# A graph attention layer on one core: the last scaling and the output in two parts with one head on ScalarE, and the weights' rounding moved ahead of a wait

## The chip, the cores and the metric

One core of one Trainium2 chip (trn2) runs the kernel. The time is the device time of one execution in microseconds (us), from the first to the last instruction and what lies around them. VectorE is DVE in the rows, ScalarE is ACT, TensorE is PE (its weight loads PEld), GpSimd is POOL, and SyncE, which here only issues DMAs, is SP. A name with a q behind it (SPq) is the sequencer or queue of that engine.

## The reference, cut to what matters

6,250 nodes with 64 features and 200,000 edges (src, dst), given in the order of dst; float32 throughout. `row` is src, `col` is dst:

```python
h = relu(layernorm(x))
e = concat(h[row], h[col])                                   # per edge, 128 features
g1 = lrelu(einsum('ef,hgf->heg', e, gate_w1))                # 4 heads, 64 hidden
alpha = lrelu(einsum('heg,hog->heo', g1, gate_w2))
a = node_vec[col] * exp(alpha)
rowsum = segment_sum(a, row)
inv = 1.0 / rowsum + 1e-16
m1 = lrelu(einsum('ef,hgf->heg', e, msg_w1))                 # 4 heads, 128 hidden
beta = lrelu(einsum('heg,hog->heo', m1, msg_w2))             # 64 per head
out = x + mean over heads of segment_sum(a * inv[row] * beta, row)
```

The kernel takes `inv` out of the sum over edges: it sums a * beta and a per node, and divides once per node at the end. That last step is where most of the change lies.

## The kernel before, in words

The nodes are in BLOCKS = 49 blocks of 128; the last holds LAST = 106. The sums lie in the tile `acc`, 128 partitions x 50 blocks x 261 float32: four heads of 64 weighed values, four sums of weights and a count. `x` stays in `xs` (128 x 49 x 64) and the output is built in `xc` of the same shape.

The work has three stages.

**The prologue** (0 to 402 us) sorts the edges by source block. VectorE does a bitonic merge sort on the tile `key` (128 x 1664, two copies), with steps of min and max (L681, L682, and L694, L695 where a merge begins) along the free axis. For the other axis TensorE transposes 13 pieces of 128x128 into PSUM (function `turn` of the tensor block, L1055 to L1066) and ScalarE copies them back (`turned`, L481 to L485), in four banks: three of 512 columns and one of 128. Beside the sort, ScalarE counts the edges of each block with 49 Sign activations (L474, each adding 1 to s_sign). VectorE waits for all of them at L794, makes counts (L795 to L797, s_count); TensorE adds them over the partitions (L1051, L1052, s_total); VectorE waits at L805 and works out how many padding keys each block needs (L806 to L814, s_padkey); SP sends these into the key tile by a DMA (L331), after which TensorE may transpose the fourth bank of the first turn (L1060). VectorE then works out which block each group belongs to (L816 to L819, s_past).

The weights are prepared in between. `lin`, the linear share of the leaky ReLUs, is scaled out of PSUM at L803, after TensorE's matmuls (s_lin), between the two waits L794 and L805. Five instructions at L820 to L824 split `lin` and the second layer's weights into high and low float16 halves; the last adds to s_wcopy. They stand behind L819 and ahead of the first merge of the first turn (`merge_step` with turn 0, which waits per part for ScalarE's copies, L838: part 1 for bank 0, part 2 for bank 1, part 3, columns 1024 to 1663, for banks 2 and 3). s_wcopy is waited for by TensorE at L1071, after its 13 transposes of turn 0 and ahead of two matmuls for the block numbers (L1074) and turn 1, and by SP at L341, ahead of eight small DMAs (L344 to L347).

**The loop** (about 425 to 4071 us) goes over 832 groups of 256 edges, six in flight, on all engines.

**The end** (from L1003). VectorE makes `inv` (L1008 to L1013: 128 x 49 x 4). Then it runs eight instructions over all 49 blocks, each 128 x 3136: four that multiply a head by its `inv` (L1016), two that add heads (L1018), one that adds these into `xc` (L1020), and one that scales by the mean and adds `xs` (L1021, s_final). Each waits for the one before (`link`). SP waits for s_final and sends 48 blocks in one DMA (L380), then the last 106 rows (L382); each row of a node is a piece of 256 bytes. The kernel ends when both have landed (L383).

Of the kernel before, what the change touches and what calls it, by code (L numbers as in the profile page):

```python
# [10 lines left out]
ALU = mybir.AluOpType  # L11
ACT = mybir.ActivationFunctionType
# [3 lines left out]
P = 128  # L16
NEG_SLOPE = 0.2
# [26 lines left out]
def gnn_preln_kernel(nc, x, src, dst, node_vec, gate_w1, gate_w2, msg_w1, msg_w2, out):  # L44
    N, D = x.shape
    E = src.shape[0]
    HEADS, G_HID, _ = msg_w1.shape
# [3 lines left out]
    BLOCKS = -(-N // P)  # L51
# [15 lines left out]
    VALS = HEADS * D  # L67
# [13 lines left out]
    with ExitStack() as ctx:  # L81
        def sb(name, shape, dt):
            return ctx.enter_context(nc.sbuf_tensor(name, shape, dt))

        def ps(name, shape, dt=F32):
            return ctx.enter_context(nc.psum_tensor(name, shape, dt))

        def sem(name):
            return ctx.enter_context(nc.semaphore(name))
# [11 lines left out]
        xs = sb("xs", [P, BLOCKS, D], F32)  # L101
        xc = sb("xc", [P, BLOCKS, D], F32)
# [12 lines left out]
        w2t = sb("w2t", [P, VALS + 2 * HEADS], F32)  # L115
        w2_hi = sb("w2_hi", [P, VALS + 2 * HEADS], F16)
        w2_lo = sb("w2_lo", [P, VALS + 2 * HEADS], F16)
        lin = sb("lin", [P, VALS + HEADS], F32)
        lin_hi = sb("lin_hi", [P, VALS + HEADS], F16)
        lin_src = sb("lin_src", [P, VALS + HEADS], F16)  # L120
        lin_dst = sb("lin_dst", [P, VALS + HEADS], F16)
        lin_lo = sb("lin_lo", [P, VALS + HEADS], F16)
# [13 lines left out]
        acc = sb("acc", [P, BUCKETS, VROW], F32)  # L136
# [53 lines left out]
        inv = key[0][:, 0:3 * BLOCKS * HEADS].rearrange("p (k b h) -> p k b h", b=BLOCKS, h=HEADS)  # L190
# [4 lines left out]
        ps_b = ps("ps_b", [P, TILES, 512])  # L195
# [33 lines left out]
        s_wcopy = sem("s_wcopy")  # L229
        s_lin = sem("s_lin")  # L230
# [39 lines left out]
        s_seg = sem("s_seg")  # L270
        s_acc = sem("s_acc")
        s_clear = sem("s_clear")
        s_final = sem("s_final")
        s_out = sem("s_out")

# [14 lines left out]
            TURNED_TO.append((TURNED_TO[-1] + PHASES_ROW + 1) % 2)  # L290
        TURNS = len(TURNED_TO)
        FINAL = ((0, PART), (PART, T))

        LAST_STEP = TILES.bit_length() - 1

# [11 lines left out]
        def _(sp):  # L307
# [68 lines left out]
            for g in TAIL:  # L376
                load(g, g % SLOTS)

            sp.wait_ge(s_final, 1)
            sp.dma_start(out[0:(BLOCKS - 1) * P, :].rearrange("(b p) d -> p b d", p=P),  # L380
                         xc[:, 0:BLOCKS - 1, :]).then_inc(s_out, 16)
            sp.dma_start(out[(BLOCKS - 1) * P:N, :], xc[0:LAST, BLOCKS - 1, :]).then_inc(s_out, 16)  # L382
            sp.wait_ge(s_out, 32)  # L383

        @block.gpsimd
        def _(pool):
# [51 lines left out]
            def step(i, u):  # L438
                g = index(i, u)
                if not (fixed(g) and g + SLOTS - 1 >= GROUPS):  # L440
                    gather(g + SLOTS - 1, (u - 1) % SLOTS)
                if not (fixed(g) and g + SLOTS >= GROUPS):
                    stage_index(g + SLOTS, i + 1, u)
                weigh(g, u % 2)
# [5 lines left out]
            for g in HEAD:  # L450
                step(0, g)
            pool.wait_ge(s_sdst, len(FINAL))
            with pool.Fori(1, LOOPS) as i:
# [6 lines left out]
        def _(act):  # L460
# [146 lines left out]
            exponentials(GROUPS - 1, 1)  # L607
            high(GROUPS - 1, 1)

        @block.vector  # L610
        def _(dve):
            chain = [0]

            def link(ins):
                chain[0] += 1
                ins.then_inc(s_v, 1)
                dve.wait_ge(s_v, chain[0])
# [30 lines left out]
            for sign in range(2):  # L648
                mine = [k.rearrange("p (c two) -> p c two", two=2)[:, :, sign] for k in (key_i[0], key_i[1])]
                last = dve.tensor_scalar(mine[0], mine[1], PLACE_BIT, KEY_BASE if sign else -KEY_BASE,  # L650
                                         ALU.logical_shift_left, ALU.bitwise_or)
# [6 lines left out]
            def settle():  # L658
                dve.wait_ge(s_cmp, compared[0])
# [89 lines left out]
            for c in range(2):  # L749
                last = dve.tensor_scalar(w1[:, c, :], w1[:, c, :], gate_size[:, c:c + 1], 1.0 - NEG_SLOPE,  # L750
                                         ALU.mult, ALU.mult)
# [10 lines left out]
            for n, w in enumerate(weight_sets):  # L762
                dve.tensor_reduce(w_low[:, n:n + 1], w, AX.X, ALU.min)
                last = dve.tensor_reduce(w_top[:, n:n + 1], w, AX.X, ALU.max)
# [22 lines left out]
            pw = power[:, :].bitcast(F32)  # L787
            for c in range(PAIRS):
# [2 lines left out]
                                         w1_hi[:, 2 * c:2 * c + 2, :], ALU.mult, ALU.subtract)  # L791


            dve.wait_ge(s_sign, BLOCKS)  # L794
            link(dve.tensor_tensor(count[:, :], sign_sum[:, 0:BLOCKS], sign_sum[:, 1:BUCKETS], ALU.subtract))  # L795
            link(dve.tensor_scalar(count[:, :], count[:, :], 0.5, None, ALU.mult))
            dve.tensor_copy(count_q[:, PAD_ROW:PAD_ROW + 2 * BLOCKS].rearrange("p (b h) -> p b h", h=2),  # L797
                            count[:, :].unsqueeze(2).to_broadcast([P, BLOCKS, 2])).then_inc(s_count, 1)

            dve.wait_ge(s_lin, 1)  # L800
            for n, (a, b, slope) in enumerate(((0, VALS, NEG_SLOPE),
                                               (VALS, VALS + HEADS, NEG_SLOPE / (1.0 - NEG_SLOPE)))):
                link(dve.tensor_scalar(lin[:, a:b], ps_b[:, 1, a:b], pw[:, 2 + n:3 + n], slope, ALU.mult, ALU.mult))  # L803

            dve.wait_ge(s_total, 1)  # L805
            link(dve.tensor_scalar(grp_i[:, :], ps_s_bank[:, 0:BUCKETS], float(GROUP - 1), None, ALU.add))  # L806
            link(dve.tensor_scalar(grp_i[:, :], grp_i[:, :], GROUP.bit_length() - 1, None, ALU.logical_shift_right))
# [9 lines left out]
            link(dve.tensor_tensor(ends[:, :], ends[:, :], ident[:, 0:BLOCKS], ALU.mult))  # L817
            link(dve.tensor_reduce(end_col[:, :], ends[:, :], AX.X, ALU.add))
            dve.tensor_scalar(iota_group[:, :], iota_group[:, :], end_col[:, 0:1], None, ALU.is_ge).then_inc(s_past, 1)  # L819
            link(dve.tensor_copy(lin_hi[:, :], lin[:, :]))  # L820
            dve.tensor_tensor(lin_lo[:, :], lin[:, :], lin_hi[:, :], ALU.subtract)
            link(dve.tensor_scalar(w2t[:, 0:VALS], w2t[:, 0:VALS], pw[:, 1:2], 1.0 - NEG_SLOPE, ALU.mult, ALU.mult))
            link(dve.tensor_copy(w2_hi[:, :], w2t[:, :]))
            dve.tensor_tensor(w2_lo[:, :], w2t[:, :], w2_hi[:, :], ALU.subtract).then_inc(s_wcopy, 1)  # L824

            def merge_step(k, first, d, turn=None, leaves=False):

# [35 lines left out]
            for t in range(1, PHASES_COL):  # L863
# [11 lines left out]
                if t == 1:  # L875

                    dve.wait_ge(s_blkp, 1)
                    for half in range(2):
                        last = dve.tensor_copy(blk_row[:, half * GROUPS // 2:(half + 1) * GROUPS // 2], ps_blk[half])
# [7 lines left out]
            settle()  # L887
            for a, z in FINAL:
                compare_done(step_merge(k, a, z, 1 << LAST_STEP))
# [113 lines left out]
            mean = stat[:, 0, 0:1]  # L1003
# [7 lines left out]
                                   ALU.add))  # L1011
            link(dve.reciprocal(inv[:, 1, :, :], inv[:, 0, :, :]))
            link(dve.tensor_scalar(inv[:, 2, :, :], inv[:, 1, :, :], 1e-16, None, ALU.add))  # L1013
            for h in range(HEADS):
                part = acc[:, 0:BLOCKS, h * D:(h + 1) * D]
                link(dve.tensor_tensor(part, part, inv[:, 2, :, h:h + 1].to_broadcast([P, BLOCKS, D]), ALU.mult))  # L1016
            for h in (0, 2):
                link(dve.tensor_tensor(acc[:, 0:BLOCKS, h * D:(h + 1) * D], acc[:, 0:BLOCKS, h * D:(h + 1) * D],  # L1018
                                       acc[:, 0:BLOCKS, (h + 1) * D:(h + 2) * D], ALU.add))
            link(dve.tensor_tensor(xc[:, :, :], acc[:, 0:BLOCKS, 0:D], acc[:, 0:BLOCKS, 2 * D:3 * D], ALU.add))  # L1020
            dve.scalar_tensor_tensor(xc[:, :, :].rearrange("p b d -> p (b d)"),  # L1021
                                     xc[:, :, :].rearrange("p b d -> p (b d)"),
                                     mean, xs[:, :, :].rearrange("p b d -> p (b d)"),
                                     ALU.mult, ALU.add).then_inc(s_final, 1)

        @block.tensor
        def _(pe):
# [52 lines left out]
            for bank in range(KEY_BANKS):  # L1080
                if bank < len(FINAL):
                    pe.wait_ge(s_splace, bank + 1)
# [125 lines left out]
```

## Time and profile before

| what | us |
|---|---|
| median of 3 runs | 4115.54 |
| lowest and highest of them | 4112.49, 4115.93 |
| the profiled execution's own time | 4113.6 |
| its span, first to last instruction | 4111.8 |
| mean granted TensorE clock | 0.959 |

The busy shares over the span are PE 90%, PEld 80%, DVE 93%, ACT 86%, POOL 71%. They are means over three stages with different limits, and the change touches only some 30 us at the end and some 25 us of the prologue. So it is read there, by the timeline of each engine: start, duration, engine, line, operation, what is written and read, shapes, how many, and in brackets how long the engine was idle before it and what ended that. Durations of neighbouring instructions overlap a little: the cost of one in a chain is the distance between two starts.

### The profile page before, as it was taken

To read this page: it belongs to the slowest core of one execution; us is meant where nothing else is said; L and a number is where in the kernel's file an instruction comes from. 1 tells how busy PE (TensorE), PEld (TensorE's weight loads), DVE (VectorE), ACT (ScalarE), POOL (GpSimd) and SP (SyncE) were. 2 spreads that over 40 slices of the span, in tenths; PEclk is the share of its full clock that TensorE was granted. 3 is DMA by queue.
4 is the path that set the end of the run, shared out by engine and by line. 5 is a ranking of instruction groups with operands and counts; after the bars stand their busy time and mean duration, and the time that the engine had idled before them with its cause. 6 is when DMAs were issued, how large, how long until landed. Compare 5 with 4: busy or idle time off the path is not lost.

```text
span 4111.8 us, 165600 instructions
## 1 busy us (share of the span) xinstructions
PE 3717.4 (90%) x52731; PEld 3300.9 (80%) x52731; DVE 3819.7 (93%) x8147; ACT 3529.5 (86%) x7926; POOL 2921.8 (71%) x3344
## 2 busy tenths in 40 slices
PE   1211999999999999999999999999999999999995
PEld 0211888888888888888888888888888888888884
DVE  8998899999999999999999999999999999999998
ACT  8422899999999999999999999999999999999994
POOL 0000787878787887878787887878787878878783
PEclk9555999999999999999999999999999999999997
DMA  1030222222221222222222122222221222212232
GB/s 37 0 34 7 46 38 37 38 37 38 38 38 38 38 38 37 38 37 38 37 38 38 38 38 37 38 38 38 37 38 37 38 37 38 38 38 38 38 38 28
DMA packets 324385, 147.40 MB, mean 36 GB/s; under 512 B 187705, under 2 KB 297474, under 8 KB 324354
## 3 DMA queue, kind: packets, MB, share of 16 engines
q1 hardware_dynamic: 270786, 91.55, 10.3%
q0 software_dynamic: 53248, 55.48, 10.1%
q8 instruction: 13, 0.21, 0.0%
q14 instruction: 18, 0.15, 0.0%
q10 hardware_dynamic: 320, 0.00, 0.0%
HBM read 140.92 MB, written 5.33 MB: 36 GB/s over the span
## 4 chain that ended last, share of the span: by engine, by line
issue 34%; POOL 26%; ACT 21%; DVE 10%; PE 6%; ACTq 1%; DVEq 1%; POOLq 1%; DMA 0%; SPq 0%
POOL vals L433 17%; ACT hid_hi L550 9%; POOL rows L426 9%; ACT feat L557 6%; ACT feat L554 3%; DVE key L681 3%; DVE vals L926 3%; DVE key L682 2%; ACTq L549 1%; PE ps_a L1064 1%; ACT hid_lo L474 1%; ACT place_t L474 1%; POOL idx L417 1%; PE ps_a L1107 1%; PE ps_b L1126 1%
## 5 line engine op out<-in xcount | busy, mean ns | idle before, releaser
L426 POOL DMA_INDIRECT rows<-node_d,idx x1664 | 1884.6, 1133 | 401.2 <-issue 280.1
L908 DVE SCALAR_TENSOR_TENSOR hid_lo<-ps_a,hid_hi 128x512 f16<-128x512 f32 x2496 | 1633.7, 685 | 203.6 <-ACT hid_hi L550 189.9
L550 ACT ACTIVATE hid_hi<-ps_a 128x512 f16<-128x512 f32 x2496 | 1389.7, 593 | 22.4 <-PE ps_a L1109 1.4
L1107 PE MATMUL ps_a<-feat,w_src 128*128 128x256 f16 x4992 | 1374.9, 275 | 7.1 <-DVE hid_lo L908 7.0
L1108 PE MATMUL ps_a<-feat,w_dst 128*128 128x256 f16 x4992 | 1361.7, 273 | 0.0
L1109 PE MATMUL ps_a<-feat,w_lo 128*128 128x256 f16 x4992 | 1361.6, 273 | 0.0
L433 POOL TENSOR_TENSOR vals<-beta,vals 128x512 f32<-128x512 f32 x832 | 870.1, 1046 | 344.5 <-DVE vals L926 337.5
L565 ACT ACTIVATE vals_hi<-vals 128x524 fp32r<-128x524 f32 x832 | 532.9, 641 | 276.1 <-POOL vals L433 276.0
L1117 PE MATMUL ps_b<-w_hi,hid_lo 128*128 128x64 f16 x6656 | 668.2, 193 | 0.0
L1116 PE MATMUL ps_b<-w_lo,hid_hi 128*128 128x64 f16 x6656 | 667.5, 193 | 0.0
L1115 PE MATMUL ps_b<-w_hi,hid_hi 128*128 128x64 f16 x6656 | 666.8, 192 | 0.0
L1107 PEld LDWEIGHTS ps_a<-feat,w_src 128*128 128x128 f16 x4992 | 483.3, 97 | 192.0 <-DVE hid_lo L908 9.9
L557 ACT ACTIVATE feat<-ps_x 64x256 f16<-64x256 f32 x1664 | 616.8, 371 | 9.9
L1117 PEld LDWEIGHTS ps_b<-w_hi,hid_lo 128*128 128x128 f16 x6656 | 588.4, 98 | 0.0
L1116 PEld LDWEIGHTS ps_b<-w_lo,hid_hi 128*128 128x128 f16 x6656 | 587.8, 98 | 0.0
L935 DVE TENSOR_TENSOR vals_lo<-vals,vals_hi 128x524 fp32r<-128x524 f32 x832 | 580.9, 698 | 4.4 <-ACT vals_hi L565 4.1
L1115 PEld LDWEIGHTS ps_b<-w_hi,hid_hi 128*128 128x128 f16 x6656 | 584.3, 97 | 0.0
L951 DVE TENSOR_TENSOR beta<-ps_b,scaled 128x520 f32<-128x520 f32 x832 | 573.1, 689 | 1.7 <-ACT scaled L592 1.7
L1109 PEld LDWEIGHTS ps_a<-feat,w_lo 128*128 128x128 f16 x4992 | 488.8, 98 | 57.8
L1153 PE MATMUL ps_s<-vals_hi,leave 128*128 128x262 f32 x1664 | 508.2, 326 | 5.9 <-DVE vals_lo L935 3.3
L1108 PEld LDWEIGHTS ps_a<-feat,w_dst 128*128 128x128 f16 x4992 | 489.8, 98 | 28.8
L592 ACT ACTIVATE scaled<-ps_b 128x520 f32<-128x520 f32 x832 | 510.6, 614 | 2.7 <-PE ps_b L1117 2.7
(190 smaller groups left out, 7408.8 us busy)
## 6 DMA issues: line engine op xcount, KB each, us to landing
place_bc<-place_d SPq DMA_DIRECT2D x832, 64.0 KB
rows<-node_d,idx POOLq DMA_INDIRECT x1664, 2.7
hblk<-hsrc_d SPq DMA_DIRECT2D x832, 32.0 KB
node_d<-node SPq DMA_DIRECT2D x1, 1625.0 KB, 21.5
hsrc_d<-node SPq DMA_DIRECT2D x2, 800.0 KB, 21.2
out_dram<-xc SPq DMA_DIRECT2D x1, 1536.0 KB
splace<-in_src_dram SPq DMA_DIRECT2D x1, 768.0 KB
sdst<-in_dst_dram SPq DMA_DIRECT2D x1, 768.0 KB
```

The costliest lines, as they stand in the source:

```text
L426: pool.indirect_dma_start(out=rows[:, u, t, :], out_offset=None, in_=node_d, in_offset=bass.IndirectOffsetOnAxis(ap=idx[:, u, t:t + 1], ax ...
L433: pool.tensor_tensor(vals[:, s, :, 0:VALS].rearrange("p t (h d) -> p t h d", d=D), beta[:, s, :, 0:VALS].rearrange("p t (h d) -> p t h d", ...
L550: act.activation(hid_hi[:, s, c, :, :], ps_a[c][:, :, :], ACT.Relu).then_inc(s_hids, 1)
L557: last = act.activation(feat[half, s, 2, :], ps_x[half, part, :], ACT.Copy)
L908: dve.scalar_tensor_tensor(hid_lo[:, s, c, :, :].rearrange("p a g -> p (a g)"), ps_a_flat[c], 0.0, hid_hi[:, s, c, :, :].rearrange("p a g ...
L935: dve.tensor_tensor(vals_lo[:, s, :, :], vals[:, s, :, :], vals_hi[:, s, :, :].bitcast(F32), ALU.subtract).then_inc(s_vals, 1)
L1107: pe.matmul(o, w1_src[:, 2 * c + k, :], feat[:, f, 0, :], start=True, stop=False)
L1108: pe.matmul(o, w1_dst[:, 2 * c + k, :], feat[:, f, 1, :], start=False, stop=False)
L1109: last = pe.matmul(o, w1_lo[:, 2 * c + k, :], feat[:, f, 2, :], start=False, stop=True)
L1115: pe.matmul(o, x_hi, hi[:, a:b], start=False, stop=False, skip_group_check=True)
L1116: pe.matmul(o, x_hi, lo[:, a:b], start=False, stop=False, skip_group_check=True)
L1117: return pe.matmul(o, x_lo, hi[:, a:b], start=False, stop=stop, skip_group_check=True)
```

## The change

The end works on the blocks in two parts, ENDS = blocks 0 to 31 and 32 to 48, all steps for the first part and then for the second. SP sends the first part's blocks when they are ready, the second's (32 to 47) later, then the 106 rows. The multiplication of head 3 goes to ScalarE: 49 activations of 128x64, one for each block (each has its own scale per partition), which start when `inv` is there (s_inv) and add to s_head after block 31 and block 48; VectorE waits for s_head ahead of the first addition that reads head 3. In the prologue the wait for s_lin, the scaling of `lin` and the five splitting instructions move ahead of the wait for s_sign.

```diff
+        ENDS = ((0, BLOCKS * 2 // 3), (BLOCKS * 2 // 3, BLOCKS))
@@ sync
-            sp.wait_ge(s_final, 1)
-            sp.dma_start(out[0:(BLOCKS - 1) * P, :].rearrange("(b p) d -> p b d", p=P),
-                         xc[:, 0:BLOCKS - 1, :]).then_inc(s_out, 16)
+            for n, (a, z) in enumerate(ENDS):
+                whole = min(z, BLOCKS - 1)
+                sp.wait_ge(s_final, n + 1)
+                sp.dma_start(out[a * P:whole * P, :].rearrange("(b p) d -> p b d", p=P),
+                             xc[:, a:whole, :]).then_inc(s_out, 16)
             sp.dma_start(out[(BLOCKS - 1) * P:N, :], xc[0:LAST, BLOCKS - 1, :]).then_inc(s_out, 16)
-            sp.wait_ge(s_out, 32)
+            sp.wait_ge(s_out, 16 * (len(ENDS) + 1))
@@ scalar
+            act.wait_ge(s_inv, 1)
+            for a, z in ENDS:
+                for b in range(a, z):
+                    own = acc[:, b, (HEADS - 1) * D:HEADS * D]
+                    last = act.activation(own, own, ACT.Copy, scale=inv[:, 2, b, HEADS - 1:HEADS])
+                last.then_inc(s_head, 1)
@@ vector, prologue: these lines now stand ahead of dve.wait_ge(s_sign, BLOCKS)
+            dve.wait_ge(s_lin, 1)
+            for n, (a, b, slope) in enumerate(((0, VALS, NEG_SLOPE),
+                                               (VALS, VALS + HEADS, NEG_SLOPE / (1.0 - NEG_SLOPE)))):
+                link(dve.tensor_scalar(lin[:, a:b], ps_b[:, 1, a:b], pw[:, 2 + n:3 + n], slope, ALU.mult, ALU.mult))
+            link(dve.tensor_copy(lin_hi[:, :], lin[:, :]))
+            dve.tensor_tensor(lin_lo[:, :], lin[:, :], lin_hi[:, :], ALU.subtract)
+            link(dve.tensor_scalar(w2t[:, 0:VALS], w2t[:, 0:VALS], pw[:, 1:2], 1.0 - NEG_SLOPE, ALU.mult, ALU.mult))
+            link(dve.tensor_copy(w2_hi[:, :], w2t[:, :]))
+            dve.tensor_tensor(w2_lo[:, :], w2t[:, :], w2_hi[:, :], ALU.subtract).then_inc(s_wcopy, 1)
@@ vector, end
-            for h in range(HEADS):
-                part = acc[:, 0:BLOCKS, h * D:(h + 1) * D]
-                link(dve.tensor_tensor(part, part, inv[:, 2, :, h:h + 1].to_broadcast([P, BLOCKS, D]), ALU.mult))
-            for h in (0, 2):
-                link(dve.tensor_tensor(acc[:, 0:BLOCKS, h * D:(h + 1) * D], acc[:, 0:BLOCKS, h * D:(h + 1) * D],
-                                       acc[:, 0:BLOCKS, (h + 1) * D:(h + 2) * D], ALU.add))
-            link(dve.tensor_tensor(xc[:, :, :], acc[:, 0:BLOCKS, 0:D], acc[:, 0:BLOCKS, 2 * D:3 * D], ALU.add))
-            dve.scalar_tensor_tensor(xc[:, :, :].rearrange("p b d -> p (b d)"),
-                                     xc[:, :, :].rearrange("p b d -> p (b d)"),
-                                     mean, xs[:, :, :].rearrange("p b d -> p (b d)"),
-                                     ALU.mult, ALU.add).then_inc(s_final, 1)
+            dve.sem_inc(s_inv, 1)
+            for n, (a, z) in enumerate(ENDS):
+                def head(h):
+                    return acc[:, a:z, h * D:(h + 1) * D]
+                for h in range(HEADS - 1):
+                    link(dve.tensor_tensor(head(h), head(h), inv[:, 2, a:z, h:h + 1].to_broadcast([P, z - a, D]), ALU.mult))
+                link(dve.tensor_tensor(head(0), head(0), head(1), ALU.add))
+                dve.wait_ge(s_head, n + 1)
+                link(dve.tensor_tensor(head(2), head(2), head(3), ALU.add))
+                link(dve.tensor_tensor(xc[:, a:z, :], head(0), head(2), ALU.add))
+                dve.scalar_tensor_tensor(xc[:, a:z, :].rearrange("p b d -> p (b d)"),
+                                         xc[:, a:z, :].rearrange("p b d -> p (b d)"),
+                                         mean, xs[:, a:z, :].rearrange("p b d -> p (b d)"),
+                                         ALU.mult, ALU.add).then_inc(s_final, 1)
```

## Rows read from the trace of the kernel before

**Rows 1.** The page: span of the profiled execution.
```profile
span 4111.8 us, 165600 instructions
```
**Rows 2.** The timeline of DVE, the end of the kernel; start us, us first.
```profile
4073.92 0.26 DVE L1013 TENSOR_SCALAR key<-key 128x196 f32<-128x196 f32 x1
4074.22 13.80 DVE L1016 TENSOR_TENSOR acc<-acc,key 128x3136 f32<-128x3136 f32 x4
4088.06 6.88 DVE L1018 TENSOR_TENSOR acc<-acc 128x3136 f32<-128x3136 f32 x2
4094.97 3.42 DVE L1020 TENSOR_TENSOR xc<-acc 128x3136 f32<-128x3136 f32 x1
4098.44 3.48 DVE L1021 SCALAR_TENSOR_TENSOR xc<-xc,stat,xs 128x3136 f32<-128x3136 f32 x1
```
**Rows 3.** The timeline of SP's queue behind them.
```profile
4101.95 0.41 SPq L380 DMA_DIRECT2D out_dram<-xc  x1
4102.40 6.38 SPq L382 DMA_DIRECT2D out_dram<-xc  x1
```
**Rows 4.** Busy time by stretch, the transfer: engines, granted clock, DMA share, GB/s.
```profile
4103.00:4108.00 5.00, 0.00 (x0) 0.00 (x0) 0.00 (x0) 0.00 (x0) 0.00 (x0) 0.50 0.96 218
...
4110.00:4111.00 1.00, 0.00 (x0) 0.00 (x0) 0.00 (x0) 0.00 (x0) 0.00 (x0) 0.50 0.30 64
```
**Rows 5.** The timeline of DVE in the prologue, around the moved instructions.
```profile
79.55 0.48 DVE L790 SCALAR_TENSOR_TENSOR w_lo<-ps_e,power,w_hi 128x256 f16<-128x256 f32 x1
91.09 0.21 DVE L795 TENSOR_TENSOR count<-sign_sum 128x49 f32<-128x49 f32 x1 [11.06 <-ACT hid_lo L474]
...
91.74 0.73 DVE L803 TENSOR_SCALAR lin<-ps_b,power 128x256 f32<-128x256 f32 x2
93.00 0.21 DVE L806 TENSOR_SCALAR grp_i<-ps_s 128x50 int32<-128x50 f32 x1 [0.53 <-PE ps_s L1052]
...
96.21 0.29 DVE L820 CAST lin_hi<-lin 128x260 f16<-128x260 f32 x1
...
97.94 0.38 DVE L694 SCALAR_TENSOR_TENSOR key<-key 128x128 f32<-128x128 f32 x1
...
100.30 0.44 DVE L694 SCALAR_TENSOR_TENSOR key<-key 128x160 f32<-128x160 f32 x1
...
103.43 0.43 DVE L681 TENSOR_TENSOR key<-key 128x256 f32<-128x256 f32 x1 [1.63 <-ACT key L485]
```
**Rows 6.** The timeline of PE in the same stretch.
```profile
51.03 0.96 PE L1045 MATMUL ps_b<-w2t,w 128*128 128x4 f32 x4
...
99.24 0.48 PE L1064 MATMUL ps_b<-ident,key 128*128 128x128 f32 x1 [3.68 <-DMA key<-pad_key]
...
102.16 1.48 PE L1064 MATMUL ps_a<-ident,key 128*128 128x128 f32 x12
```
**Rows 7.** The timeline of ACT in the same stretch: copies of turned keys.
```profile
99.75 0.28 ACT L485 ACTIVATE key<-ps_b 128x128 f32<-128x128 f32 x1 [3.56 <-PE ps_b L1064]
102.80 1.57 ACT L485 ACTIVATE key<-ps_a 128x512 f32<-128x512 f32 x3 [2.77 <-PE ps_a L1064]
```
**Rows 8.** Timelines of DVE and ACT elsewhere: instructions near the new ones.
```profile
105.70 1.02 DVE L681 TENSOR_TENSOR key<-key 128x832 f32<-128x832 f32 x1
...
8.05 1.89 DVE L647 SCALAR_TENSOR_TENSOR key<-blk_i,splace 128x1664 int32<-128x1664 int32 x1 [0.15 <-DVE blk_i L645]
...
173.63 0.35 ACT L497 ACTIVATE acc<-xs,stat 128x64 f32<-128x64 f32 x1
173.87 0.20 ACT L497 ACTIVATION_READ_ACCUMULATOR acc<-xs,stat 128x1 f32 x1
...
229.42 8.05 ACT L507 ACTIVATE acc<-xs,stat 128x64 f32<-128x64 f32 x24
```
**Rows 9.** Busy time by stretch: DVE merges with ACT busy, and with ACT idle.
```profile
105.70:109.70 4.00, 0.00 (x0) 0.00 (x0) 3.93 (x5) 4.00 (x36) 0.00 (x0) 0.90 0.00 2
281.66:285.65 3.99, 0.00 (x0) 0.00 (x0) 3.92 (x5) 0.00 (x0) 0.00 (x0) 0.50 1.39 74
```

More of the change, by code:

```diff
@@ L272, in gnn_preln_kernel @@
         s_clear = sem("s_clear")
+        s_inv = sem("s_inv")
+        s_head = sem("s_head")
         s_final = sem("s_final")
@@ L798, in _ @@
                             count[:, :].unsqueeze(2).to_broadcast([P, BLOCKS, 2])).then_inc(s_count, 1)
[L800 to L803, printed above, removed]
             dve.wait_ge(s_total, 1)
@@ L819, in _ @@
             dve.tensor_scalar(iota_group[:, :], iota_group[:, :], end_col[:, 0:1], None, ALU.is_ge).then_inc(s_past, 1)
[L820 to L824, printed above, removed]
             def merge_step(k, first, d, turn=None, leaves=False):
```

## The prediction, made before the change was run

> **What bounds the kernel now.** Start with the sizes. The span is 4111.8 us [rows 1], the profiled execution took 4113.6 us. The loop in the middle is untouched by the diff, and its code is neither moved nor resized, so I give it the same time. What is left is two short stretches, each read by the timeline of its engines.
>
> The end first, as everything in it is in series. After the last small step of `inv` [rows 2] VectorE runs eight large instructions from 4074.22 to 4101.92 us: 27.70 us in which no other engine works. The reader is to see that the starts are 3.46 us apart while one lasts 3.42 us, so a chained instruction costs its duration and 0.036 us. Then SP issues the output [rows 3], from 4101.95 us. The transfer runs at a steady 218 GB/s [rows 4], so the 1.60 MB (6,250 rows of 256 bytes) take 7.34 us; from the end of L1021 to the end of the span are 9.88 us, so 2.54 us are there whatever the size: the issue, a start, the short second transfer with its lower rate, the last line of [rows 4], and the landing.
>
> The prologue second. VectorE is done with the weights at 80.03 us and sits idle for 11.06 us, until ScalarE's last Sign [rows 5]. The seven moved instructions lie behind that: two of them (0.73 us, L803) just before another wait of 0.53 us for TensorE's totals, five (from 96.21 to 97.94, 1.73 us) ahead of the merge of turn 0. The reader should not stop at the 11.06 us, but follow what VectorE meets next: TensorE got the fourth bank's padding keys at 99.24 us, its wait put down to that DMA [rows 6]; ScalarE's copy of that bank is done at 100.03 [rows 7]; after two matmuls for the block numbers TensorE begins turn 1 at 102.16; ScalarE copies at 102.80; and VectorE, which has finished its merge, waits 1.63 us for that copy, until 103.43 [rows 5].
>
> **The change, part by part.**
>
> *Fewer and shorter passes on VectorE.* I need the duration of two forms that the trace does not have, 128x2048 (32 blocks) and 128x1088 (17). Two rows of the same operation fix a line: 3.42 us at 3136 elements [rows 2] and 1.02 us at 832 [rows 8] give 1.041 ns an element and 0.16 us fixed. With the 0.036 us of the chain, 2048 elements cost 2.33 us and 1088 cost 1.33 us; L1021's form is 0.06 us longer [rows 2]. Each part has six plain ones and one of L1021's form. Part one is 6 x 2.33 + 2.39 = 16.3 us, part two 6 x 1.33 + 1.39 = 9.4 us, together 25.7 against 27.7: a gain of **2.0 us**. (One pass over 3136 columns is saved, 3.27 us, and six more instructions cost 0.20 us each.)
>
> *Small additions.* A semaphore added to by VectorE's sequencer (s_inv) has its like ahead of L647, where the gap was 0.15 us instead of 0.04 [rows 8]: 0.13 us. The two waits on s_head, when they are already met, I take at 0.03 us each, the gap of a chained wait; bounds 0 and 0.15 each. Loss **0.2 us**.
>
> *Head 3 on ScalarE.* 49 activations of 128x64 with one operand per partition. Nearest is L497, the same size with one such operand: it gives way to the next instruction after 0.24 us [rows 8]. L507, with two such operands, ran 24 in 8.05 us, 0.335 us each. I take 0.24, as the new form has one. ScalarE has been idle since its last `vals_hi`, so it starts on s_inv at about 4074.35 us and has 32 done after 7.7 us, at 4082.0; VectorE wants them after three products and one addition, 4 x 2.33 = 9.3 us, at 4083.7. All 49 are done at 4086.1, and part two asks at about 4096. So the cost is **0**, with 1.7 us of cover. If it were 0.335 us each, 32 would take 10.7 us and VectorE would wait 1.4 us once, in part one; part two stays covered. A faster ScalarE gains nothing, so the bounds are 0 and 1.4 us of loss. Queued behind VectorE's wait on s_head are two additions and the final step of the part, and SP's issue behind these.
>
> *The first output transfer.* s_final reaches 1 at about 4074.2 + 0.13 + 16.3 = 4090.7 us. 32 blocks are 4,096 rows, 1.049 MB, at 218 GB/s 4.81 us [rows 4]: gone by about 4096, long before part two ends at 4074.22 + 25.9 = 4100.1 us. What remains behind it is 0.55 MB, 2.53 us, and the fixed 2.54 us. SP has nothing else in its queue there. The small last transfer was held in issue for 6.38 us behind the large one [rows 3], and is now held behind a third of that, which is inside the 2.53 us. A gain of **4.8 us**; it can't be more, as only these bytes leave earlier. From below: if the added DMA made the last ones pay a second start and landing, all of the 2.54 us above would be there twice, and 2.3 us were left.
>
> A page speaks for such a cost. The Trainium skill, DMA: Bandwidth & Descriptors, section Anatomy of one DMA, puts some 2 us of fixed setup and completion on each transfer; paid in series by the added one, an estimate from that page, it would leave 4.6 us of the whole gain instead of 6.6. I go by the overlap, because the two transfers of before were both inside 9.88 us with one such remainder [rows 1 to 4], and the first part's landing is waited for by nobody until the end.
>
> *The moved weights' work.* Its inputs are there: TensorE finished its matmuls for `lin` at 51.99 us [rows 6], and the seven instructions, 2.5 us by their own rows, fit between 80.03 and 91.09 us [rows 5]. What goes behind: L803 leaves the stretch before the totals, but VectorE then waits for TensorE from 91.8 instead of 92.5, until the same 93.00. That is 0, and with it L806 to L819 and the padding keys' DMA stay where they are. The five splits leave, so the merge of turn 0 starts at 96.21 instead of 97.94. Its first two parts take 2.36 us [rows 5], so it is at part three at 98.57 and not at 100.30; there it needs ScalarE's copy of the fourth bank, which ends at 100.03 as before [rows 7]. So part three begins about 0.25 us earlier and ends at 101.55, and then turn 1's first copy is awaited until 103.43, since TensorE's order (fourth bank at 99.24, block numbers, turn 1 at 102.16) is set by the DMA and not by VectorE. s_wcopy comes earlier, but TensorE reached that wait at 99.5, when it had been met since 98.0; and SP's wait on it stands behind its waits for s_posn and s_node, which end far later. No DMA and nothing of GpSimd's is passed. I take **0**, bounds 0 and 1.7 us of gain; a loss is excluded as long as the 11.06 us cover stands. Without that cover it would be moved for nothing.
>
> **Sum.** 2.0 - 0.2 + 4.8 + 0 = 6.6 us, so the span goes to 4105.2 and the execution to 4107.0 us. The median of the runs shown lies 1.9 us above the profiled execution; I carry that over: **4108.9 us**. That is 0.16% less. About 0.2%, 8.2 us, is what a measurement of this kernel can tell from no change (its three runs lie 3.4 us apart), so a change that does all it says is still likely to be called the same.
>
> **The rivals.**
>
> *The sort gains as well.* If VectorE were the engine that sets turn 0 (the profile's waits put to another releaser, or the padding keys' DMA landing earlier than its row says), the 1.73 us would come on top: 8.3 us, 4107.2 us. Against it is the 1.63 us of idle time right behind the merge, and the 3.68 us that TensorE waited for the DMA [rows 5, 6]: both would have to be used up first. 12%.
>
> *The end gives less.* ScalarE at L507's rate costs 1.4 us, a second fixed cost of the transfer 2 to 2.5 us: a gain of 2.7 to 5.2 us, 4110.3 to 4112.8 us. For it is that no row has this form of activation; against it rows 8 for the former and the two overlapping transfers [rows 3, 4] for the latter. 12%.
>
> *Slower: the two engines hinder each other in `acc`.* Both now read and write one tile for the 11.8 us of ScalarE's work. If VectorE's passes were stretched there, a factor of 1.56 takes the 6.6 us back and from there it is slower; at 2.3 it loses 15 us and ends at 4117.3 us or more. Against it: VectorE's merges take 3.93 us busy in 4.00 with ScalarE full of small activations, and 3.92 in 3.99 with ScalarE idle [rows 9]. Nothing in the profile speaks for it but that none of these shared a tile. 6%.
>
> That the change doesn't do what it says would here be a first transfer that is not early: 1.8 us gained, 4113.7 us. The order of SP's queue excludes it almost wholly; it is counted within the 12% before.
>
> **How the numbers follow.** My forecast has 70%. Of it, a gain of 6.6 us read with the spread of the runs is over 8.2 us in somewhat less than a quarter of cases: 16% faster, 54% the same. The first rival is two thirds faster (8% and 4%), the second the same (12%), the third nearly all slower (5% and 1%). Sums: 24% faster, 71% the same, 5% slower. The range: its low end is the first rival less the 3.4 us by which runs differ, 4104; its high end the second rival's 4112.8 us, 4113. Beyond it lie the third rival and the outermost tails.
>
> **What would show it.** Seven VectorE instructions of about 2.29 us and seven of about 1.29 us, no idle time over 0.2 us between them; 49 activations 0.24 us apart, from 4074.35 on; an issue at about 4090.7 us and the next at about 4100.1, the span ending 5.1 us after that. In the prologue the idle time before L795 shrinks by 2.5 us, a wait for ScalarE's copy of the fourth bank appears in the merge, and the merge behind turn 1's copies still begins at about 103.4 us. I am wrong if that last one comes earlier, if VectorE waits on s_head, if its passes are longer while ScalarE works, or if more than 5.6 us follow the last issue.

## The result, and the profile after

The changed kernel took 4109.71 us (median of 20 runs, 4106.74 to 4111.03), the kernel before 4116.63 us beside it (20 runs, 4112.49 to 4119.47): a ratio of 0.9982, 95% interval 0.9976 to 0.9988. The medians lie 6.9 us or 0.17% apart, inside the bound of 0.2% that the prediction gave for what can be told in so long a kernel, though the interval is clear of 1. Forecast were 6.6 us less and 4108.9 us. The profiled execution took 4106.74 us, with a span of 4105.0 us against 4111.8 [rows 1].

The end first. This is VectorE's timeline in the changed kernel, to be held against [rows 2]:

```profile
4073.97 0.26 DVE L1028 TENSOR_SCALAR key<-key 128x196 f32<-128x196 f32 x1
4074.38 6.94 DVE L1034 TENSOR_TENSOR acc<-acc,key 128x2048 f32<-128x2048 f32 x3
4081.36 2.29 DVE L1035 TENSOR_TENSOR acc<-acc 128x2048 f32<-128x2048 f32 x1
4083.68 2.29 DVE L1037 TENSOR_TENSOR acc<-acc 128x2048 f32<-128x2048 f32 x1
...
4088.34 2.35 DVE L1039 SCALAR_TENSOR_TENSOR xc<-xc,stat,xs 128x2048 f32<-128x2048 f32 x1
4090.60 3.94 DVE L1034 TENSOR_TENSOR acc<-acc,key 128x1088 f32<-128x1088 f32 x3
...
4098.56 1.35 DVE L1039 SCALAR_TENSOR_TENSOR xc<-xc,stat,xs 128x1088 f32<-128x1088 f32 x1
```

And this is ScalarE's line in it, then SP's queue, to be held against [rows 3], from timelines of the same execution; the last one begins later and shows the second large DMA by itself:

```profile
4074.33 11.81 ACT L621 ACTIVATE acc<-acc,key 128x64 f32<-128x64 f32 x49 [5.44 <-DVEq L1029]
```
```profile
4090.72 9.60 SPq L386 DMA_DIRECT2D out_dram<-xc  x2
4100.36 1.02 SPq L388 DMA_DIRECT2D out_dram<-xc  x1
```
```profile
4099.93 0.38 SPq L386 DMA_DIRECT2D out_dram<-xc  x1
```

What to see: 49 activations in 11.81 us, 0.24 us each, begun 0.05 us ahead of VectorE's first product. No bracket stands in VectorE's rows, so it never waited for s_head: from L1035 to L1037, the place of that wait, are 2.32 us, as between its other passes. The first DMA goes out at 4090.72 us, the second at 4099.93, and from the end of VectorE's work (4099.91 us) to the end of the span are 5.1 us where it had been 9.88. The busy time by stretch of the changed kernel (columns as in [rows 4]) shows the second transfer at the rate of before, the first one over by 4096 us but for a rest (its start lies in the first row, hence the 187), and VectorE at work beside it, in passes of 1.29 us as worked out from its line:

```profile
4091.00:4096.00 5.00, 0.00 (x0) 0.00 (x0) 4.86 (x5) 0.00 (x0) 0.00 (x0) 0.50 0.82 187
4096.00:4100.00 4.00, 0.00 (x0) 0.00 (x0) 3.84 (x3) 0.00 (x0) 0.00 (x0) 0.50 0.13 29
4101.00:4103.00 2.00, 0.00 (x0) 0.00 (x0) 0.00 (x0) 0.00 (x0) 0.00 (x0) 0.50 0.97 221
```

The prologue. VectorE's timeline, against [rows 5]:

```profile
82.15 0.43 DVE L817 TENSOR_TENSOR w_lo<-w2t,w_hi 128x264 f16<-128x264 f32 x1
91.13 0.21 DVE L821 TENSOR_TENSOR count<-sign_sum 128x49 f32<-128x49 f32 x1 [8.54 <-ACT hid_lo L480]
...
92.96 0.21 DVE L826 TENSOR_SCALAR grp_i<-ps_s 128x50 int32<-128x50 f32 x1 [1.10 <-PE ps_s L1070]
...
100.02 0.45 DVE L708 SCALAR_TENSOR_TENSOR key<-key 128x160 f32<-128x160 f32 x1 [1.43 <-ACT key L491]
...
103.97 0.43 DVE L695 TENSOR_TENSOR key<-key 128x256 f32<-128x256 f32 x1 [2.44 <-ACT key L491]
...
106.67 1.02 DVE L695 TENSOR_TENSOR key<-key 128x832 f32<-128x832 f32 x1
```

And TensorE's, against [rows 6]:

```profile
99.20 0.48 PE L1082 MATMUL ps_b<-ident,key 128*128 128x128 f32 x1 [3.62 <-DMA key<-pad_key]
99.47 1.60 PE L1092 MATMUL ps_x<-iota_group,steps 128*128 128x416 f32 x2
100.86 1.59 PE L1092 MATMUL ps_e<-iota_group,steps 128*128 128x416 f32 x2
102.24 2.67 PE L1082 MATMUL ps_a<-ident,key 128*128 128x128 f32 x12
```

Of the 2.5 us that left the places behind the wait, 2.3 are found again as idle time: 0.57 us more ahead of L826, a new wait of 1.43 us in the merge, and 0.81 us more behind it, less the 0.5 us of these by which turn 1's first copy came later. So no gain, as forecast. But the merge behind turn 1 began at 103.97 us and not at the forecast 103.4, and the first step over all 1664 columns at 106.67 us, where it had been 105.70 [rows 8]: almost 1 us lost. Turn 1's twelve transposes took 2.67 us and not 1.48 [rows 6], and VectorE's merge waits for the copies behind them. Whether the change did that is asked of the runs below.

**Where the time went, by stage.** The stages are: up to GpSimd's first copy of indices (402.45 us before, 403.43 after, from its timeline); from there to the last small step of the inverse (to 4073.92 and 4073.97); from there to the end of the span. Before: 402.4, 3671.5 and 37.9 us. After: 403.4, 3670.5 and 31.0 us. The end gave 6.85 us, the prologue took 1.0 us, and the loop, whose code did not change, was 0.9 us shorter.

### The profile page after: what moved, and what is told of

It reads as the page before. It is cut to its first block, busy times and chain, and to the rows that moved or that the text cites. A ratio compares the mean times of both kernels' runs of the same rounds, so it can differ in the third digit from the quotient of the medians.

```text
span 4105.0 us, 165658 instructions
## 1 busy us (share of the span) xinstructions
PE 3716.7 (91%) x52731; PEld 3305.0 (81%) x52731; DVE 3817.9 (93%) x8153; ACT 3541.7 (86%) x7975; POOL 2917.3 (71%) x3344
## 4 chain that ended last, share of the span: by engine, by line
issue 34%; POOL 26%; ACT 21%; DVE 10%; PE 6%; ACTq 1%; DVEq 1%; POOLq 1%; DMA 0%; SPq 0%
POOL vals L439 17%; ACT hid_hi L556 9%; POOL rows L432 9%; ACT feat L563 6%; ACT feat L560 3%; DVE key L695 3%; DVE vals L941 3%; DVE key L696 2%; ACTq L555 1%; PE ps_a L1082 1%; ACT hid_lo L480 1%; ACT place_t L480 1%; PE ps_a L1125 1%; POOL idx L423 1%; PE ps_a L1126 1%
```

## The experiments

The loop was between 3669.2 and 3673.8 us in the twelve profiled executions of this study, so the ratio of a kernel says less about its end than its profile does. "The end" below is the stretch from the start of the last small step of the inverse to the end of the span: 37.88 us before, 31.03 us after. "The first full step" is the start of the first 128x832 step of the sort behind turn 1: 105.70 and 106.67 us.

**The end alone** (e1_end_only): the changed kernel with the weights' work back in its two old places.

> The end in two parts with head 3 on ScalarE, the prologue as before. My theory (the end gives all of the gain, the prologue's move gives nothing): the stretch from the start of the last small step of the inverse to the end of the span is 31.0 us as in the changed kernel (37.9 in the kernel before), the ratio is 0.9983 to 0.9985, some 6.8 us less. The rival that the move in the prologue gives 1.7 us: this kernel is that much slower than the changed one. Turn 1 of the sort (13 transposes of 1.48 us in all with the clock granted in full before, at the lower level after the change): if the clock there depends on the move, this kernel has it granted as the kernel before and VectorE goes on at 103.4 us; if it is chance, it can be either.

Measured: ratio 0.9984 (0.9975 to 0.9993), and the end 31.02 us. The end gives the whole gain. Turn 1's transposes took 2.63 us and the first full step began at 106.66 us, though the prologue is that of the kernel before; so a loss of this size comes without the move too.

**The prologue alone** (e2_prologue_only): the kernel before with the moved lines.

```diff
+            dve.wait_ge(s_lin, 1)
...
+            dve.tensor_tensor(w2_lo[:, :], w2t[:, :], w2_hi[:, :], ALU.subtract).then_inc(s_wcopy, 1)
+
             dve.wait_ge(s_sign, BLOCKS)
...
-            dve.tensor_tensor(w2_lo[:, :], w2t[:, :], w2_hi[:, :], ALU.subtract).then_inc(s_wcopy, 1)
```

> The weights' work ahead of the wait for the counts, the end as before. My theory: no gain, ratio 0.9995 to 1.0005; the idle time ahead of the counts falls from 11.06 to 8.5 us, and VectorE goes on behind turn 1 at 103.4 us, or at 104.0 where TensorE's transposes of turn 1 run at the lower clock. Rival (VectorE sets the pace there): 1.7 us less, ratio 0.9996, and VectorE behind turn 1 at 101.7 us. Rival (the move itself brings the lower clock to turn 1): 1 us more, ratio 1.0002, and GpSimd's first index copy at 403.4 us instead of 402.4.

Measured: ratio 0.9998 (0.9989 to 1.0007); idle ahead of the counts 8.57 us; VectorE behind turn 1 at 103.65 us, the transposes 1.75 us, the first full step at 105.92 us. GpSimd's first copy was at 402.45 us, as in the kernel before. No gain, and nearly no loss. An effect of 1.7 us (0.0004) is within the interval of the ratio, so this rests on the trace.

**One part instead of two** (e3_one_part_scalar) and **all heads on VectorE** (e4_two_parts_vector): the two halves of the change in the end, each without the other.

```diff
-        ENDS = ((0, BLOCKS * 2 // 3), (BLOCKS * 2 // 3, BLOCKS))
+        ENDS = ((0, BLOCKS),)
```

> The changed kernel, but the end in one part: all 49 blocks in each of VectorE's instructions, one large output transfer, head 3 on ScalarE. My theory: seven passes of 3.46 us, the wait for ScalarE covered by 4 passes of 13.8 us against 11.8 us of activations, so the stretch from the last small step to the end is 37.9 - 3.46 + 0.2 = 34.6 us. If the two engines hindered each other, VectorE's passes would be longer than 3.42 us while ScalarE works.

```diff
-                for h in range(HEADS - 1):
+                for h in range(HEADS):
...
-                dve.wait_ge(s_head, n + 1)
```

> The changed kernel, but with all four heads scaled on VectorE (no activations in the end): two parts, two large transfers. My theory: 16 instructions, 8 of about 2.3 and 8 of about 1.3 us, 29.1 us in all against 27.7 in one part, and 4.8 us of transfer hidden, so the stretch from the last small step to the end is 34.5 us: the split alone gives 3.4 us, ScalarE's head another 3.5. If each transfer had its own fixed cost in series, the split would give about 1.3 us: 36.6 us.

Measured, both against the kernel before: ratio 0.9992 (0.9982 to 1.0002) each; the end 34.59 and 34.57 us. Neither half would be told from noise by its ratio here; the profile gives 3.29 us for ScalarE's head alone and 3.31 us for the split alone, and with both 6.85. Of the 0.25 us that the two sizes lack of this, 0.20 are one instruction: the split alone adds eight instructions, with the head gone to ScalarE it adds seven. From the timeline of the first of them:

```profile
4077.52 10.35 DVE L1034 TENSOR_TENSOR acc<-acc,key 128x3136 f32<-128x3136 f32 x3
4087.90 3.42 DVE L1035 TENSOR_TENSOR acc<-acc 128x3136 f32<-128x3136 f32 x1
4091.36 3.42 DVE L1037 TENSOR_TENSOR acc<-acc 128x3136 f32<-128x3136 f32 x1
```

ScalarE's 11.81 us lie beside the first of these rows and part of the second, in the same tile, and the passes are 3.46 us apart as in [rows 2]: 10.38 us for three. ScalarE's activations were 0.24 us apart there too, as those of L497 [rows 8]. The third rival, two engines hindering each other in `acc`, is out.

**A second operand per activation** (e5_two_operands): what the cover of s_head is worth.

```diff
-                    last = act.activation(own, own, ACT.Copy, scale=inv[:, 2, b, HEADS - 1:HEADS])
+                    last = act.activation(own, own, ACT.Identity, scale=inv[:, 2, b, HEADS - 1:HEADS], bias=zero[:, 0:1])
```

> The changed kernel with ScalarE's 49 activations as Identity with a zero bias read per partition, so with two operands per partition instead of one. If their number sets the cost, as the 0.24 us of the form with one and the 0.335 us of the form with two in the prologue say, the activations are 0.335 us apart, 32 take 10.7 us, VectorE waits on s_head for 1.4 to 1.5 us in part one and not in part two, and the stretch from the last small step to the end is 31.0 + 1.4 = 32.4 us. If the cost has another cause (the Relu of that row), they stay 0.24 us apart and the end stays at 31.0 us.

Measured: the end 32.41 us; ratio 0.9984 (0.9973 to 0.9995). ScalarE's line and VectorE's around the wait, from two timelines of this kernel:

```profile
4075.45 16.34 ACT L621 ACTIVATE acc<-acc,zero,key 128x64 f32<-128x64 f32 x49 [5.44 <-DVEq L1029]
```
```profile
4082.48 2.29 DVE L1035 TENSOR_TENSOR acc<-acc 128x2048 f32<-128x2048 f32 x1
4086.26 2.29 DVE L1037 TENSOR_TENSOR acc<-acc 128x2048 f32<-128x2048 f32 x1 [1.49 <-ACT acc L621]
```

0.333 us each instead of 0.241, and the wait is 1.49 us, in part one only. The edit changes two things, the function (Identity for Copy) and the number of operands read per partition. The rows of other functions speak for the number: a Square with one such operand gave way after 0.24 us (L497), a Relu with two after 0.335 (L507) [rows 8], and a Copy with none after 0.14, by these rows of the kernel before:

```profile
104.41 0.28 ACT L491 ACTIVATE acc<-xs 128x64 f32<-128x64 f32 x1
104.55 0.22 ACT L491 ACTIVATION_READ_ACCUMULATOR acc<-xs 128x1 f32 x1
```

So the price goes with the number of operands over four functions; one function with one and with two was not run. The Trainium skill, ScalarE: Activation LUTs, section What ACT_TABLE_LOAD costs, says that each such operand adds some 93 ns to an activation. Between these two runs it was 92 ns.

**Another split** (e6_split_38): 38 and 11 blocks instead of 32 and 17.

```diff
+        ENDS = ((0, 38), (38, BLOCKS))
```

> The changed kernel with the parts 0 to 37 and 38 to 48 instead of 0 to 31 and 32 to 48. VectorE's total stays 25.5 us. Part one is issued at about 19.2 us after the inverse instead of 16.4, its 1.25 MB take 5.7 us and end when part two is ready; what is left is 10 blocks, 0.33 MB, 1.5 us instead of 2.4. My theory: 0.9 us less, 30.1 us from the last small step to the end. If a transfer behind another pays a start of its own that the longer cover hid so far, no gain: 31.0 us.

Measured: the end 30.10 us, 0.93 us less; ratio 0.9981 (0.9970 to 0.9992). SP's queue:

```profile
4092.45 6.80 SPq L386 DMA_DIRECT2D out_dram<-xc  x2
4099.30 0.54 SPq L388 DMA_DIRECT2D out_dram<-xc  x1
```
```profile
4098.87 0.38 SPq L386 DMA_DIRECT2D out_dram<-xc  x1
```

The second large DMA goes out at 4098.87 us, 6.4 us after the first, when the first is not quite through, and the time from there to the end of the span is 0.94 us shorter than with 16 blocks, where six blocks at 218 GB/s are 0.90. So the second transfer pays the start and the landing that the single one of before paid, and the first adds none of its own to the path, even without slack between the two. The Trainium skill, DMA: Bandwidth & Descriptors, section Anatomy of one DMA — SWDGE (gpsimd) path, gives the fixed 2 us weighed in the prediction for transfers that GpSimd issues. The two here are SP's, and no such cost in series is seen between them: the end was 30.10 us, where 31.0 was expected if a transfer behind another paid a start of its own.

**More work behind L819** (e7_more_behind): how much slack the old place of the weights' work had.

```diff
+            for again in range(3):
+                link(dve.tensor_copy(lin_hi[:, :], lin[:, :]))
+                link(dve.tensor_tensor(lin_lo[:, :], lin[:, :], lin_hi[:, :], ALU.subtract))
             link(dve.tensor_copy(lin_hi[:, :], lin[:, :]))
```

> The kernel before with three repeats of the rounding of lin (a copy of about 0.33 and a subtraction of about 0.38 us, 2.1 us in all) behind L819, ahead of turn 0's merge. My theory: VectorE has 1.63 us of slack there, so what lies behind L819 costs nothing up to that: VectorE goes on behind turn 1 some 0.4 to 0.6 us later than 103.43 us (or than 104.0 at the lower clock). Rival (VectorE sets the pace): 2.1 us later.

Measured: ratio 1.0002 (0.9990 to 1.0013), too wide to tell an effect of this size. In the trace the repeats took 2.38 us (turn 0's merge began at 100.32 instead of 97.94 us), and VectorE went on behind turn 1 at 104.70 us, 1.27 us later. Neither figure that was expected. TensorE's row tells why, here with that of the kernel before ahead of it:

```profile
99.51 1.60 PE L1074 MATMUL ps_x<-iota_group,steps 128*128 128x416 f32 x2
```
```profile
100.55 1.72 PE L1077 MATMUL ps_x<-iota_group,steps 128*128 128x416 f32 x2 [0.83 <-DVE w_lo L827]
```

The path that runs out first is not VectorE's merge but s_wcopy, which TensorE waits for ahead of the block numbers. 2.38 us of work moved these by 1.04 us, so the slack was 1.34 us and not 1.63. The other 0.23 of the 1.27 us lie in the block numbers themselves: from their start to turn 1's were 2.88 us instead of 2.65. That there was slack, and that it is over 1 us, stands.

**TensorE's order** (e8_numbers_first): if it is TensorE's sequence behind the padding keys' DMA that sets the pace, the block numbers should run during the wait for it.

```diff
+            def block_numbers():
+                pe.wait_ge(s_past, 1)
+                pe.wait_ge(s_wcopy, 1)
...
                     elif n == 0 and bank == KEY_BANKS - 1:
+                        block_numbers()
                         pe.wait_ge(s_padin, 16)
...
-            pe.wait_ge(s_past, 1)
-            pe.wait_ge(s_wcopy, 1)
```

> The changed kernel with TensorE's two matmuls for the block numbers ahead of the fourth bank's transpose of turn 0, so that they fill its wait for the padding keys' DMA. My theory (behind turn 0 it is TensorE's order and that DMA that set the pace, and the weights' move only gains once TensorE's order lets it): the numbers run from about 96.3 us, turn 1 begins at 99.7 instead of 102.2 us, VectorE goes from turn 0's merge into the next without a wait for turn 1 over 0.3 us, and its first step over all 1664 columns behind turn 1 begins at 103.8 us instead of 105.7 (106.7 after the change, at the lower clock). GpSimd's first index copy at about 400.5 us instead of 402.3 to 403.4. Ratio 0.9978 to 0.9980. Rival (something else holds turn 1): no difference to the changed kernel beyond the 1 us of the clock.

Measured: ratio 0.9977 (0.9968 to 0.9986), which overlaps that of the changed kernel, the end 31.04 us, the first full step at 103.84 us, GpSimd's first copy at 400.70 us. Its TensorE:

```profile
96.27 0.96 PE L1078 MATMUL ps_x<-iota_group,steps 128*128 128x416 f32 x2 [0.72 <-DVE iota_group L839]
97.07 0.86 PE L1078 MATMUL ps_e<-iota_group,steps 128*128 128x416 f32 x2
99.17 0.33 PE L1091 MATMUL ps_b<-ident,key 128*128 128x128 f32 x1 [1.23 <-DMA key<-pad_key]
99.34 1.03 PE L1091 MATMUL ps_a<-ident,key 128*128 128x128 f32 x8
101.42 0.66 PE L1091 MATMUL ps_a<-ident,key 128*128 128x128 f32 x4 [1.05 <-DVE key L709]
```

Now TensorE waits for VectorE's merge (the last row), and VectorE waits behind it for 0.20 us only: the pace has changed hands. The first full step is 1.9 us earlier than in the kernel before and 2.8 us earlier than in the changed kernel, whose turn 1 was slow by 1 us.

**The same order with the weights in their old place** (e9_numbers_first_old_weights).

> The same reordering of TensorE in the kernel before, whose weights' work still lies behind L819. My theory: the numbers now wait for the weights' last instruction and begin at 98.1 instead of 96.3 us, so the fourth bank is transposed at about 100.8 instead of 99.2 us, ScalarE's copy of it is done at 101.6, turn 0's merge ends at 103.1, and the first step over all 1664 columns begins at about 105.3 us: 0.4 us gained on the kernel before, 1.5 us short of the run with both. So the weights' move is worth 1.5 us there, and 0 in TensorE's old order.

Measured: ratio 0.9997 (0.9987 to 1.0008), the first full step at 106.05 us, 0.35 us later than in the kernel before, where 0.4 us earlier was expected.

```profile
98.38 1.73 PE L1060 MATMUL ps_x<-iota_group,steps 128*128 128x416 f32 x2 [2.61 <-DVE w_lo L824]
99.90 1.59 PE L1060 MATMUL ps_e<-iota_group,steps 128*128 128x416 f32 x2
101.28 0.42 PE L1073 MATMUL ps_b<-ident,key 128*128 128x128 f32 x1
```

The block numbers wait for the weights, as foreseen, and then take 2.9 us where they took 1.7 in the run before (a step that I had not priced). So between these two traces the move is worth 2.2 us (106.05 against 103.84), 1.2 us of which are those slower matmuls, and in the old order it is worth nothing. In the traces neither of the two edits gains alone; the ratios can't tell it.

**Both, and a little more for ScalarE** (e10_both): that order, the parts at block 36, and head 2 of the second part on ScalarE too.

```diff
+        ENDS = ((0, 36), (36, BLOCKS))
...
+            for n, (a, z) in enumerate(ENDS):
+                for h in range(HEADS - 1 - n, HEADS):
+                    for b in range(a, z):
+                        own = acc[:, b, h * D:(h + 1) * D]
```

> The changed kernel with that reordering, the parts at blocks 0 to 35 and 36 to 48, and ScalarE scaling head 2 of the second part as well (49 + 13 activations, 14.9 us, done long before VectorE asks for them at about 20.6 us). My theory: VectorE's part one ends 18.7 us after the start of the last small step, part two, six passes of 1.06 us, at 25.1 us, the first transfer at 24.8 us, 12 blocks are left: 29.4 us from the last small step to the end of the span, 1.6 us less than the changed kernel, and the prologue as in the run with the reordering. Ratio 0.9973 to 0.9976.

Measured: 4102.52 us against 4113.54, ratio 0.9973 (0.9962 to 0.9983), the end 29.32 us, the first full step at 103.84 us. By stages that is 8.6 us from the end and 1.8 from the prologue. It has the lowest ratio of all the kernels here, with an interval that overlaps that of the changed kernel.

## Why the prediction held, and where it did not

**The passes.** Two rows of one operation gave a line, and the line gave 2.29 and 1.29 us for forms that the trace did not have; measured 2.29 and 1.29. From the end of the last small step to the end of VectorE's work were 25.7 us, and the sum had 25.9. The difference is at the border of the parts, where the next product is not chained to the last step and starts 0.09 us before that ends, and in the waits on s_head, which cost nothing.

**ScalarE.** 0.24 us each as taken; the bound of 1.4 us from L507 was a real one, e5 shows it at 1.49.

**The transfer.** 4.8 us as worked out from the rate. e4 and e6 show that it stays so without ScalarE's part and without slack. In the sum the end stood at 6.6 us, and was 6.85; two DMAs went out at 4090.72 and 4099.93 us, where 4090.7 and 4100.1 were forecast.

**The prologue.** That the move gives nothing was right, and e1 and e2 show it. With fast transposes in turn 1 VectorE went on at 103.50 us in e4 and 103.30 in e5, and the first full step came at 105.77 and 105.56 us against 105.70 of the kernel before. But in the changed kernel's own trace the step "VectorE goes on at 103.4 us" missed: it was 104.0, and the full steps 1 us later. The term that I had held fixed is turn 1's twelve transposes, 1.48 us by its row. They took 2.67, 2.66, 1.50, 1.47 and 2.07 us in the changed kernel and in e3 to e6, which all have the same prologue, and 2.63 us in e1, which has the old one. So either prologue comes with either time, and the 1 us is not what the change does each time. Each kernel has one trace, so whether the change makes the slow case more frequent is not shown. What the expectations of e1, e2, e7 and e8 call the lower clock is this slow case; the granted clock of the changed kernel reads 1.00 there (see the last section). On the slack of the old place, the prediction named both paths, the 1.63 us ahead of the merge behind turn 1 and s_wcopy, met at 98.0 and asked for at 99.5 us; the expectation of e7 went by the first alone, and the second is the tighter.

**The total.** 4108.9 us against 4109.7, and 4107.0 against 4106.74 for the profiled execution. That closeness has some luck in it: the prologue's 1.0 us was made up by 0.9 us of a loop whose spread is 4.6 us. The 1.9 us carried from the profiled execution to the median were a reading of three runs; over twenty they are 3.0 us in both kernels.

**The rivals.** That the sort gains as well was wrong for this change, though e8 shows that the gain is there once TensorE's order is changed. That the end gives less, and that the engines hinder each other, did not come about. One sum of the last is off: at a factor of 2.3, 11.8 us of ScalarE's work would put 15.3 us on the forecast, so the kernel would end at 4124 us, not 4117.3.

## What to carry to other kernels

Idle time in front of an instruction is a free place to put work, but moving work there gains only if what it leaves behind is on the path: follow it to the next wait on every engine that it feeds, semaphores included, and expect the wait to grow by what was moved. When an order on another engine stands behind it, look at what the two changes give together, as each may give nothing alone. In a long kernel with a small edit, read the stages of the trace, each against its own stage of before: here the end was foreseen to 0.1 us in every experiment and to 0.25 in the changed kernel, while the ratio could hardly tell 3 us.

## What the runs showed of the hardware

TensorE's float32 transposes of 128x128 run at two rates in this stretch, 0.22 and 0.11 us apart (421 and 273 ns by their rows), a factor near two as between its levels of 1.2 and 2.4 GHz, but the granted clock of the stretch reads 1.00 in both of these traces. Busy time of the stretch 102.20 to 103.20 us, of the kernel before and then of the changed one; the first pair after the length is TensorE's busy time and count, the third number from the end the granted clock:

```profile
102.20:103.20 1.00, 1.00 (x11) 1.00 (x10) 0.00 (x0) 0.40 (x1) 0.00 (x0) 1.00 0.00 0
```
```profile
102.20:103.20 1.00, 1.00 (x6) 0.95 (x5) 0.00 (x0) 0.00 (x0) 0.00 (x0) 1.00 0.00 0
```

Eleven against six instructions in one microsecond, at the same reading of the granted clock. Two other traces have the clock in the record. These are e2's rows for the block numbers and for the end of turn 1, and between them the kernel before with the same matmuls for the block numbers:

```profile
100.00:102.00 2.00, 2.00 (x4) 0.90 (x3) 1.40 (x4) 0.00 (x0) 0.00 (x0) 0.50 0.00 0
```
```profile
100.00:102.00 2.00, 2.00 (x4) 0.90 (x3) 1.80 (x6) 0.03 (x1) 0.00 (x0) 1.00 0.00 0
```
```profile
102.80:103.70 0.90, 0.90 (x11) 0.90 (x9) 0.05 (x1) 0.68 (x2) 0.00 (x0) 1.00 0.00 0
```

In e2 the reading is 0.50 (1.2 GHz) while the matmuls are slow, and 1.00 (2.4 GHz) once the transposes have the fast rate. It falls between 99.2 and 99.4 us, just behind 3.6 us without work for TensorE, and returns between 102.6 and 102.8 us, inside turn 1. In e4 it returns earlier, between 102.2 and 102.4 us, and the twelve transposes took 1.50 us instead of e2's 1.75. So in these two traces the slow rate is the lower clock, and the time of turn 1 goes with the moment at which the clock returns. The kernel before takes the same time for the block numbers at a reading of 1.00; the likely reading is that its record lacks a change of the clock, and that is not shown further. A reading of 1.00 is therefore to be held against the time of one instruction.

With an idle time of 0.72 us before them the matmuls for the block numbers took the faster rate (e8 and e10), with 2.61 us the slower (e9). What decides when in turn 1 TensorE changes its rate stays open; the runs show only that it differs between traces of kernels with the same instructions up to there, by up to 1.2 us for one turn.

The small last DMA held SP's queue longer the more was under way before it: 6.38 us behind 48 blocks [rows 3], 1.02 us behind 16, 0.54 us behind 10. No run shows that this adds to the end.
